# A graph layer on one Trainium2 core: the last group in halves, a deeper buffer for P, a shorter gather ring and two more tiles of Q picked on TensorE

### What does this kernel compute?

```python
h = jnp.maximum(_layernorm(x, axis=-1), 0.0)
x_col = h[dst]
feat = concat([x_col, h[src] - x_col], axis=-1)
messages = relu(feat @ W1 + b1) @ W2 + b2          # 128 x 128 each half of W1
out = segment_max(messages, dst)                   # 0 where a node has no edge
x = x + out
```

### Which lines change?

The ring goes from 31 to 26 buffers (14 in G, 12 in the space of x). The buffers for P's bf16 parts go from three to six, and of the first eight loads of row data two instead of eight are issued between the stores of P; the other six follow with the first windows. A second set of 49 steps (94 to 142) picks Q rows for group 146, tiles 2 and 3 alone, so that these matmuls are 256 columns wide except the first; the first set moves to steps 40 to 88, for group 92. The last group, number 195, is worked off as two halves of two tiles, each with its own semaphore for the gathers and its own matmuls, relu, maximum, turn and copy.

```diff
-    GRING = 19
+    GRING = 14
     XRING = NT // GT
     RING = GRING + XRING
-    PS = 3
+    PS = 6
-    PG_STEP = 60
-    PG = PG_STEP + NBLK + 3
-    PG_LOAD = PG_STEP + 3
+    PG_STEPS = [40, 40 + NBLK + 5]
+    PGS = [PG_STEPS[0] + NBLK + 3, PG_STEPS[1] + NBLK + 3]
+    PG_FIRST = [0, GT // 2]
...
-                if 1 <= b <= AHEAD:
+                if 1 <= b <= 2:
                     load_row(b - 1)
...
             for g in range(AHEAD):
                 load_windows(g)
+                if g >= 2:
+                    load_row(g)
...
+                i = pick_at(g - PG_AHEAD)
+                if i is not None:
+                    load_block(i)
...
                 wait(pool, "gi_done", g - RING + 1)
-                for t in tiles_in(g):
-                    pool.indirect_dma_start(edge_rows(g, t), None, q_table[:, :], idx_of(g * GT + t)).then_inc(signal, 16)
+                for t in tiles_pool(g):
+                    pool.indirect_dma_start(edge_rows(g, t), None, q_table[:, :], idx_of(g * GT + t)).then_inc(signal or arrived(g, t), 16)
...
+            def pick_block(i):
+                k, b = i // NBLK, i % NBLK
+                n, cols = nodes_in(b), slice(PG_FIRST[k] * P if b > 0 else 0, GE)
+                if b == 0 and k > 0:
+                    pe.wait_ge(S_["h_done"], PGS[k - 1] + 1)
+                pe.wait_ge(block_in[i % QB], 16 * (i // QB + 1))
+                pe.wait_ge(S_["pg_equal"], i + 1)
+                pe.matmul(bank[5][:, cols], q_blocks[0:n, i % QB, :], pg_onehot[0:n, i % 2, cols], start=(b == 0), stop=False
                           ).then_inc(S_["pg_block"], 1)
...
+            def add_half(h):
+                g = NG - 1
+                pe.wait_ge(last_in[h], 16 * HT)
+                for t in range(h * HT, (h + 1) * HT):
+                    i = pe.matmul(A_ps[(g + h) % 2][:, t * P:(t + 1) * P], edge_rows(g, t), ident[:, :], start=False, stop=(t % HT == HT - 1))
+                i.then_inc(S_["gi_done"], 1)
...
+            broadcast_half(1)
+            add_half(0)
+            turn(NG - 2)
+            messages_half(0)
+            select(NG - 2)
+            add_half(1)
+            turn_half(0)
+            messages_half(1)
+            select_again()
+            turn_half(1)
+            select_half(0)
+            select_half(1).then_inc(S_["sel_done"], 1)
```

More of the change, by code:

```diff
@@ L58, in gnn_kernel @@
     NBLK = -(-N // P)
-    PG_STEP = 60
-    PG = PG_STEP + NBLK + 3
-    PG_LOAD = PG_STEP + 3
+    PG_STEPS = [40, 40 + NBLK + 5]
+    PGS = [PG_STEPS[0] + NBLK + 3, PG_STEPS[1] + NBLK + 3]
+    PG_FIRST = [0, GT // 2]
+    NPICK = 2 * NBLK
+    PG_AHEAD = 3
     QB = 4
+    assert PGS[0] <= PG_STEPS[1] and PGS[1] < NG - 2
     assert NRAW <= GRING
@@ L71, in gnn_kernel @@
     p_index = nc.dram_tensor("p_index", (R, RE), i32, kind="Internal").ap()
-    pg_src = nc.dram_tensor("pg_src", (1, GE), f32, kind="Internal").ap()
+    pg_src = nc.dram_tensor("pg_src", (2, GE), f32, kind="Internal").ap()
     s_index = nc.dram_tensor("s_index", (R, RE), i32, kind="Internal").ap()
@@ L181, in gnn_kernel @@
         gathered = [sem(f"gathered{c}") for c in range(RING)]
+        last_in = [sem(f"last_in{h}") for h in range(2)]
+        HT = GT // 2
+        HE = GE // 2
         win_in = [sem(f"win_in{c}") for c in range(AHEAD)]
@@ L199, in tiles_gathered, with pick_at, picked, tiles_pool @@
         def tiles_gathered(g):
-            return sum(len(tiles_in(k)) for k in range(g % RING, g + 1, RING) if k != PG)
+            return sum(len(tiles_pool(k)) for k in range(g % RING, g + 1, RING))
         def tiles_of_q(g):
-            return sum(len(tiles_in(k)) for k in range(NRAW, g + 1) if k != PG)
+            return sum(len(tiles_pool(k)) for k in range(NRAW, g + 1))
+        def pick_at(s):
+            for k in range(2):
+                if PG_STEPS[k] <= s < PG_STEPS[k] + NBLK:
+                    return k * NBLK + s - PG_STEPS[k]
+            return None
+        def picked(g, t):
+            return g in PGS and t >= PG_FIRST[PGS.index(g)]
+        def tiles_pool(g):
+            return [t for t in tiles_in(g) if not picked(g, t)]
         def nodes_in(b):
@@ L210, in q_bank @@
         def q_bank(g):
-            return bank[5] if g == PG else A_ps[g % 2]
+            return bank[5] if g in PGS else A_ps[g % 2]
         def uses(slots, c, n):
@@ L241, in act_tiles, with arrived, half_cols @@
             return [t for t in tiles_at(s) if t % 2 == 1]
+        def arrived(g, t):
+            return last_in[t // HT] if g == NG - 1 else gathered[g % RING]
+        def half_cols(h):
+            return slice(h * HE, (h + 1) * HE)
         def edge_rows(g, t):
@@ L288, in _ @@
             sp.wait_ge(S_["src_f_act"], 1)
-            sp.dma_start(pg_src[:, :], src_row_f[PG // GR:PG // GR + 1, PG % GR * GE:(PG % GR + 1) * GE]).then_inc(S_["pg_stored"], 16)
+            for k, g in enumerate(PGS):
+                sp.dma_start(pg_src[k:k + 1, :], src_row_f[g // GR:g // GR + 1, g % GR * GE:(g % GR + 1) * GE]).then_inc(S_["pg_stored"], 16)
             sp.wait_ge(S_["rows_ready"], 2)
@@ L310, in load_windows @@
                 base = sp.value_load(base_c[0:1, g:g + 1], min_val=0, max_val=N - WN)
+                if g == 0:
+                    p_planes_stored(sp)
                 wait(sp, "px_done", g - AHEAD + 1)
@@ L314, in load_windows, with load_sources, load_block @@
                 sp.dma_start(x_win[:, c, :], x[bass.ds(base, WN), :]).then_inc(xw_in[c], 16)
[L316 to L320, removed]
+            def load_sources(k):
+                wait(sp, "pg_equal", k * NBLK)
+                sp.dma_start(pg_src_all, bass.AP(pg_src.tensor, k * GE, [[0, P], [1, GE]])).then_inc(S_["pg_src_in"], 16)
+            def load_block(i):
+                b = i % NBLK
+                wait(sp, "pg_block", i - QB + 1)
+                sp.dma_start(q_blocks[0:nodes_in(b), i % QB, :], q_table[b * P:b * P + nodes_in(b), :]).then_inc(block_in[i % QB], 16)
             sp.wait_ge(S_["base_c_ready"], 1)
@@ L323, in _ @@
                 load_windows(g)
-            sp.wait_ge(S_["pg_stored"], 16)
+                if g >= 2:
+                    load_row(g)
+            sp.wait_ge(S_["pg_stored"], 32)
             q_table_stored(sp)
-            sp.dma_start(pg_src_all, bass.AP(pg_src.tensor, 0, [[0, P], [1, GE]])).then_inc(S_["pg_src_in"], 16)
+            load_sources(0)
             for g in range(AHEAD, NG):
@@ L329, in _ @@
                 load_windows(g)
-                if PG_LOAD <= g < PG_LOAD + NBLK:
-                    load_block(g - PG_LOAD)
+                i = pick_at(g - PG_AHEAD)
+                if i is not None:
+                    load_block(i)
+                if g - PG_AHEAD == PG_STEPS[1] - 1:
+                    load_sources(1)
             store_window(sp, NG - 2)
@@ L365, in _, with gather @@
             q_table_stored(pool)
-            def gather(g, signal):
+            def gather(g, signal=None):
                 c = g % RING
-                if g == PG:
-                    return
                 wait(pool, "gi_done", g - RING + 1)
-                for t in tiles_in(g):
-                    pool.indirect_dma_start(edge_rows(g, t), None, q_table[:, :], idx_of(g * GT + t)).then_inc(signal, 16)
+                for t in tiles_pool(g):
+                    pool.indirect_dma_start(edge_rows(g, t), None, q_table[:, :], idx_of(g * GT + t)).then_inc(signal or arrived(g, t), 16)
             def flat(table):
@@ L396, in slow_setup @@
                     pool.wait_ge(S_["slow_table"], 16 * (a + 1))
-                pool.wait_ge(S_["pg_stored"], 16)
+                pool.wait_ge(S_["pg_stored"], 32)
                 pool.wait_ge(S_["pg_zero"], 1)
@@ L430, in slow_gather @@
                     pool.wait_ge(S_["raw_evac"], g + 1)
-                elif g != PG:
+                else:
                     gather(g, S_["slow_gather"])
@@ L434, in slow_gather @@
                 pool.wait_ge(S_["slow_idx"], 16 * (g + 1))
-                signal = S_["slow_pg"] if g == PG else S_["slow_raw"] if g < NRAW else gathered[g % RING]
+                if g == PGS[1]:
+                    pool.wait_ge(S_["gi_done"], PGS[0] + 1)
+                    pool.memset(pg_wide, 0.0).then_inc(S_["pg_zero"], 1)
+                    pool.wait_ge(S_["pg_zero"], 4)
                 for t in tiles_in(g):
-                    rows = pg_wide[:, t * F:(t + 1) * F] if g == PG else edge_rows(g, t)
+                    signal = S_["slow_pg"] if picked(g, t) else S_["slow_raw"] if g < NRAW else None
+                    rows = pg_wide[:, t * F:(t + 1) * F] if picked(g, t) else edge_rows(g, t)
                     pool.indirect_dma_start(rows, None, p_table[:, :],
                                             bass.IndirectOffsetOnAxis(ap=idx_p[:, t:t + 1], axis=0),
-                                            compute_op=ALU.add).then_inc(signal, 16)
```

(135 more changed lines are left out.)

### What does the profiler show before the change?

One profiled execution on the slowest core, in us unless ns is written; L12 is line 12 of the kernel. 1 busy time (PEld: TensorE's weight loads), 2 busy tenths in 40 slices (PEclk: granted clock), 3 DMA queues, 4 the chain that ended last, 5 costly groups with the idle time before them and its releaser, 6 DMA issues.

```text
span 991.1 us, 18677 instructions
## 1 busy us (share of the span) xinstructions
PE 875.6 (88%) x5002; PEld 580.4 (59%) x5002; DVE 528.9 (53%) x1324; ACT 367.6 (37%) x641; POOL 739.2 (75%) x788
## 2 busy tenths in 40 slices
PE   4766499999999999999999999999999878887886
PEld 3665366666666665566655566666666545555554
DVE  5784355555556554444444445555556545444453
ACT  4883222223222245555555552223322222222222
POOL 6777777777777777777777777777777777777773
PEclk9896599999999999999999999999999999999999
DMA  9568565555555555555555555555555444444431
GB/s 216 175 193 229 173 156 137 139 142 135 137 140 138 142 144 141 136 137 136 134 136 137 136 132 131 139 141 138 136 135 140 131 122 121 121 121 121 122 85 35
DMA packets 116920, 137.75 MB, mean 139 GB/s; under 512 B 51692, under 2 KB 75168, under 8 KB 116627
## 3 DMA queue, kind: packets, MB, share of 16 engines
q1 hardware_dynamic: 78920, 77.47, 28.7%
q0 software_dynamic: 24896, 51.04, 21.2%
q10 hardware_dynamic: 13000, 8.05, 2.9%
HBM read 123.83 MB, written 15.82 MB: 141 GB/s over the span
## 4 chain that ended last, share of the span: by engine, by line
POOL 32%; PE 25%; issue 17%; DMA 12%; ACT 7%; DVE 6%; ACTq 1%; SPq 1%; DVEq 0%; POOLq 0%
POOL G L373 18%; POOL x_sb L373 13%; PE bank L726 9%; ACT H L604 6%; DMA out_dram<-res 5%; PE bank L712 5%; PE bank L740 5%; PE bank L720 4%; DMA p_planes<-p_part 2%; DMA G<-q_table,idx_all 1%; DVE onehot L894 1%; DVE res L922 1%; DVE t_win L918 1%; DMA G<-in_x_dram,idx_all 1%; DMA end_row<-in_dst_dram 1%
## 5 line engine op out<-in xcount | busy, mean ns | idle before, releaser
L373 POOL DMA_INDIRECT G<-q_table,idx_all x452 | 428.8, 949 | 137.8 <-issue 135.3
L911 DVE TENSOR_TENSOR_SCAN S<-rowbuf,S,bank 128x512 f32<-128x512 bf16 x195 | 249.6, 1280 | 400.6 <-PE bank L726 398.9
L373 POOL DMA_INDIRECT x_sb<-q_table,idx_all x284 | 269.2, 948 | 86.6 <-issue 86.3
L604 ACT ACTIVATE H<-bank,b_col 128x512 f32<-128x512 f32 x196 | 134.7, 687 | 530.2 <-PE bank L712 248.4
L740 PEld LDWEIGHTS bank<-ST,L 128*42 128x42 f32 x1568 | 160.7, 118 | 149.5 <-ACT ST L610 147.2
L726 PE MATMUL bank<-H,w_sb 128*128 128x512 f32 x392 | 222.1, 649 | 23.8 <-ACT H L604 0.3
L740 PE MATMUL bank<-ST,L 128*42 128x129 f32 x1568 | 212.1, 277 | 0.7 <-ACT ST L610 0.7
L712 PE MATMUL bank<-ident,G 128*128 128x128 f32 x988 | 141.2, 287 | 25.7 <-DMA G<-q_table,idx_all 25.6
L712 PEld LDWEIGHTS bank<-ident,G 128*128 128x128 f32 x988 | 124.6, 194 | 62.0 <-DMA G<-q_table,idx_all 32.5
L732 PE MATMUL bank<-ident,S 128*128 128x128 f32 x784 | 119.2, 275 | 0.4 <-DVE S L911 0.4
L726 PEld LDWEIGHTS bank<-H,w_sb 128*128 128x128 f32 x392 | 59.7, 191 | 99.2 <-ACT H L604 98.1
(11 more groups left out here) (95 smaller groups left out, 398.9 us busy)
## 6 DMA issues: line engine op xcount, KB each, us to landing
rowbuf<-rows_dram SPq DMA_DIRECT2D x196, 256.0 KB
G<-q_table,idx_all POOLq DMA_INDIRECT x452
p_win<-p_planes SPq DMA_DIRECT2D x196, 31.5 KB
x_sb<-q_table,idx_all POOLq DMA_INDIRECT x284
x_win<-in_x_dram SPq DMA_DIRECT2D x196, 21.0 KB
out_dram<-res ACTq DMA_DIRECT2D x194, 21.0 KB
p_planes<-p_part SPq DMA_DIRECT2D x12, 336.0 KB
out_dram<-in_x_dram ACTq DMA_DIRECT2D x1, 3125.0 KB, 13.7
```

Of the source, the lines that this page charges most:

```text
L373: pool.indirect_dma_start(edge_rows(g, t), None, q_table[:, :], idx_of(g * GT + t)).then_inc(signal, 16)
L604: act.activation(H[:, g % 2, :], q_bank(g)[:, :], ACT.Relu, bias=b1_col[:, :]).then_inc(S_["h_done"], 1)
L911: dve.tensor_tensor_scan(S[:, k, :], rowbuf[:, g % AHEAD, 1, :], M_ps[:, :], initial, ALU.add, ALU.max).then_inc(S_["scan_done"], 1)
```

### How fast was the old version?

| what | value |
|---|---|
| time, median of 3 runs | 993.32 us (992.8 to 995.22) |
| profiled execution, its own time | 992.95 us |
| its span in the trace | 991.1 us |
| PE busy | 875.6 us (88%) |
| POOL busy | 739.2 us (75%) |
| first matmul of the main loop starts | 117.60 us |
| PE busy between 200 and 300 us | 96.93 us |
| PE busy between 800 and 900 us | 79.47 us |
| the last group: four tiles added, PE | 1.16 us |
| relu, ACT | 0.69 us |
| times W2, PE | 1.13 us |
| segmented maximum, DVE | 1.28 us |
| turned, PE | 0.66 us |
| copied, ACT | 0.60 us |
| selected, PE | 1.08 us |

### What happened to the run time?

Run time stayed within half a per cent, down by 0.29%.

| | before | after |
|---|---|---|
| median of 8 runs | 993.43 us (992.48 to 995.22) | 990.46 us (989.37 to 991.11) |
| ratio, 95% interval | | 0.9971 (0.9962 to 0.9980) |
| profiled execution, its span | 991.1 us | 988.3 us |
| first matmul of the main loop | 117.60 us | 105.64 us |
| first wait of PE for a gather, from 690 us on | 781.62 us | 840.16 us |

The kernel is 3.0 us faster, a little over half of the 5.3 us of the forecast. In the two traces the 2.8 us of span come in about equal parts from two places: the last gather is issued 1.36 us sooner, and what follows it takes 1.44 us less.

What follows compares the result with a forecast made beforehand. The prediction took POOL's unbroken gathers to set the end, with PE having some 41 us spare. From 993.3 us it took 2.5 for two fewer gathers and 2.8 for the halved tail: 988.0 us, range 985.5 to 991.0.

Steps and rivals of the forecast that it cites:

- over 0.3%: Whole kernel: faster than before by more than 0.3%, chance 0.82; within 0.3% had 0.13, slower 0.05.
- That POOL's gathers set the end, and PE has time for the further picks: Main loop: POOL issues gathers every 1.253 us without a break; PE has some 41 us spare, the picks add 21 us.
- half a pick: PE's steps in the second set: each of 49 half-wide picks adds about 0.43 us, 21 us in all.
- The shorter ring: POOL's gathers: not stopped, as group 26 is issued near 132 us and needs group 0 added, near 119.
- the buffers are worth nothing to the end: Start of main loop: six P buffers begin it some microseconds earlier, giving PE slack and nothing to the end.
- the first term: POOL's gathers: two fewer end POOL 2.5 us sooner.
- the second term: Tail behind the last landing: halves of add, relu, W2, maximum, turn and copy save 2.75 us; taken as 2.8.
- perhaps 0.4 us: Tail: second half's wait for the selection of the group before; overlap with the shorter maximum gives about as much back.
- The strongest way to the other side: PE: half-wide picks cost whole ones or wait for ACT, taking 42 us or more; PE sets the end, about 994 us.

### Why was the prediction right in its sign and took two terms too large?

The main cause of the 3.0 us (993.43 to 990.46 us): POOL issues two gathers fewer and the last of them 1.36 us sooner, and with the last group in halves the work behind that gather is 1.44 us shorter, 11.75 us in place of 13.2. The forecast had both places, with 2.5 and 2.8 us. The time lies 0.5 us below the upper end of its range, 991.0 us, and the gain of 0.29% (0.20 to 0.38) just short of the "over 0.3%" to which it gave a chance of 0.82.

**That POOL's gathers set the end, and PE has time for the further picks: right up to the last two groups.** The forecast gave half a pick 0.43 us of PE; a step grew from 4.00 to 4.43 us. PE caught up with the gathers at 840 us, not at 782, and still waited for them near the end. The shorter ring held POOL up nowhere: no pause between two gathers was over 0.32 us. By the trace, the earlier start of the main loop, by 12.0 us, only gave PE time. The times don't show that the buffers are worth nothing to the end, as the forecast had it: with the longer ring, three buffers for P and the row loads of before put back, the kernel took 992.51 us, 0.9983 (0.9974 to 0.9993) of the kernel before, where the change has 0.9971 (0.9962 to 0.9980). In its one trace PE still waited 0.51 us for the gathers of group 194, the last but one, and the last gather was issued 2.87 us later because gathers took longer on the way, by 1.4 us between 50 and 112 us and by 1.3 us beside the second set of picks.

**That two gathers fewer end POOL 2.5 us sooner: the first term mis-sized, at 1.36 us in the traces.** The step took every gather as 1.253 us, whatever DVE does. But a gather that begins 0.1 us into DVE's one-hot instruction takes 1.03 us on average in place of 0.94, and 0.96 us if it begins 0.2 us into it. With steps of 4.43 us, two steps are 8.86 us and seven gathers 8.75: each delay of 0.11 us brings the seventh gather after it to the same spot, so that the meeting can repeat while the second set of picks runs. In the change's trace it came three, three and six times in a row, and between 560 and 760 us 1.4 us in all were lost to gathers longer than 0.944 us. In three other kernels with both sets of picks it was 1.0 to 2.8 us, and in the three without the second set 0.3 to 0.4. With the one-hot's column read from PSUM, gathers of that phase took 0.945 and 0.944 us, and 0.4 us were lost in the stretch. That shows the cause of this loss; the time of that kernel, 990.15 us, isn't clearly below the change's. From the kernel before to the change, 1.2 us more were lost in the stretch, POOL's first gather from the table came 0.2 us later, and 0.3 us less were lost between 50 and 112 us, largely while the first stage still ran; together that is about the 1.1 us by which the term was too large. That early loss was 1.7 us in the change's trace and up to 3.6 us in other kernels, with 2.0 in the kernel before; there long gathers lie beside DVE's instructions, most of them the subtractions for P, and no run took those away.

The Trainium skill, page "SBUF — State Buffer", section "Who interferes with whom", describes such a lock: a `tensor_scalar` in a mode that uses both DVE ports takes the pair it shares with GpSimd, and a DVE instruction with one SBUF input outside those modes doesn't contend. No run here shows the mode in which the one-hot ran. The traces agree with the second half by the kernel with the column in PSUM, where gathers that began 0.0 to 0.3 us after the instruction's start took 0.944 to 0.945 us. With the first they agree only in part: the lock is said to last for the whole instruction, but a one-hot that begins 0.3 us into a gather of 0.94 us takes its 0.33 us as ever; those that begin 0.5 to 0.7 us into it took longer, up to 0.57 us.

**That the halves shorten the tail by 2.8 us: the second term mis-sized, at 1.44 us.** Its first part held: from the second half's add to the end of the span are 7.1 us, where from the whole add it was 9.95, so 2.85 less. What failed is the wait of "perhaps 0.4 us" for the group before. Between group 194's add and the second half's add PE now has the rest of group 194's step, 4.0 us, and then the second half's spread, the first half's add and multiplication, and group 194's turn and selection, together 6.95 us by its own order and ACT's. The last landing comes sooner, 5.84 us after group 194's in the change's trace (979.94 after 974.10 us): the last gathers of the two groups are issued 5.0 us apart, and the later one took 3.4 us to land, the earlier one 2.5. So PE is late for the second half even when it begins group 194 on time, and the add started 4.65 us after the last gather's issue in place of 3.24: 1.41 us of the 2.85 were given back. With the halves alone added to the kernel before, PE's distance was 6.94 us and that of the landings 5.57, the tail 11.7 us, and the time 992.21 us, 1.3 to 1.5 us below before. With the last group whole in an otherwise changed kernel PE waited for the last landing again, and the tail was 13.3 us. No run put PE's work at the end in another order, so how much of the 1.4 us that would give back isn't shown.

**The strongest way to the other side**, half a pick that costs as much as a whole one, didn't come about: it cost 0.43 us, a whole one 0.87.

What stays open: by the medians the halves were worth 2.8 to 3.1 us within the change (993.57 us without them) and 1.3 to 1.5 without the rest. The traces give 1.5 us in both cases, and put the rest down to gathers held on the way. With one trace of each kernel it can't be told how much of that belongs to the kernel and how much to the execution. With one gather more ahead of the last two the time was 991.60 us; its trace shows no wait for it, yet the median is 0.8 to 1.1 us above the change's.

### What carries over to other kernels?

When a tail is split so that its second part waits for less, work out when the engine gets to that part by its own program order: here the order of the two last groups, 6.94 us, was longer than the 5.6 to 5.8 us between their landings, and half the gain went there. A change of a step's length also changes which instructions of two engines meet; where seven gathers (8.75 us) fall just short of two steps (8.86 us) and each meeting costs the difference, they go on meeting. Where GpSimd's gathers set the time, it can pay to give a DVE instruction that runs beside them an input in PSUM: here it got twice as long, 0.66 us in place of 0.33, and 1.0 us of gathers' delay went, though the kernel's time doesn't show a gain clear of the noise.

### What did the runs show of the hardware?

Gathers and the one-hot `tensor_scalar` hold each other for only part of their length: in the change's trace a gather that begins 0.1 us after the DVE instruction's start took 1.03 us on average in place of 0.94, one at 0.2 us 0.96, and at 0.0 and 0.3 us none was held; the DVE instruction took up to 0.57 us in place of 0.33 if it began 0.5 to 0.7 us into a gather. With its second input in PSUM the instruction took 0.66 to 0.69 us, and gathers took 0.944 to 0.945 us at each of these distances.

PE's wait for a late landing can be followed by a slower clock. In the kernel with the one-hot from PSUM, PE waited 1.87 us for group 193, and its next adds took 1.85 us in place of 1.16, as these lines of its timeline show:

```profile
969.66 1.85 PE L784 MATMUL bank<-ident,G 128*128 128x128 f32 x8 [1.87 <-DMA G<-q_table,idx_all]
...
974.93 1.16 PE L784 MATMUL bank<-ident,G 128*128 128x128 f32 x8
```

Its busy time by stretch gives the granted clock (after the busy times of PE, PEld, DVE, ACT and POOL):

```profile
960.00:969.00 9.00, 6.93 (x40) 4.11 (x38) 5.55 (x12) 2.35 (x4) 6.87 (x8) 1.00 0.23 58
969.00:973.00 4.00, 3.34 (x14) 3.06 (x15) 0.49 (x2) 1.28 (x2) 3.09 (x4) 0.62 0.23 65
973.00:977.00 4.00, 3.77 (x24) 2.37 (x23) 2.67 (x5) 0.87 (x2) 3.09 (x4) 0.96 0.23 56
```

The mean of 0.62 between 969 and 973 us is a clock that lay at its lower level, 1.2 GHz, for most of the stretch. That step took 5.27 us in place of 4.00, and the whole end followed it. With the last group whole and with one gather more, waits of 1.78 and 1.92 us at that group were followed by a fall too (a mean of 0.66 over the next 5 us). In the change's own trace a wait of 2.11 us there was followed by none (mean 1.00 from 970 to 977 us), so the length of the wait alone doesn't tell.
